# The first layer's loop of eight passes written out

**Profiler page.** One profiled execution on the slowest core, in us unless ns is written; L12 is line 12 of the kernel. 1 busy time (PEld: TensorE's weight loads), 2 busy tenths in 40 slices (PEclk: granted clock), 3 DMA queues, 4 the chain that ended last, 5 costly groups with the idle time before them and its releaser, 6 DMA issues. The chain is left out here.

```text
span 1944.2 us, 40411 instructions
## 1 busy us (share of the span) xinstructions
PE 1772.3 (91%) x11436; PEld 1197.1 (62%) x11436; DVE 1229.9 (63%) x3493; ACT 1014.0 (52%) x2406; POOL 395.2 (20%) x642
## 2 busy tenths in 40 slices
PE   5799999999999999999999986779999999999995
PEld 4566666666667667667666743346666566666663
DVE  3266776776766767777787664337776566665662
ACT  1245455455454555555545553346656566666662
POOL 6202131131131121221213111112211111211120
PEclk9799999999999999999999987799999999999997
DMA  4212222222232231232222223124443344443431
GB/s 160 60 29 67 78 70 55 73 78 58 62 86 50 64 95 46 69 88 51 72 78 71 62 82 95 32 70 109 110 125 103 97 111 111 107 126 100 113 98 44
DMA packets 170006, 158.23 MB, mean 81 GB/s; under 512 B 33692, under 2 KB 144168, under 8 KB 169768
## 3 DMA queue, kind: packets, MB, share of 16 engines
q1 hardware_dynamic: 159496, 135.39, 25.8%
q0 software_dynamic: 8960, 20.73, 4.8%
q10 hardware_dynamic: 1440, 0.75, 0.1%
HBM read 89.47 MB, written 58.12 MB: 76 GB/s over the span
## 5 line engine op out<-in xcount | busy, mean ns | idle before, releaser
L1018 ACT ACTIVATE prob<-sps 128x324 f32<-128x324 f32 (+1 forms) x1392 | 562.6, 441 | 373.7 <-PE sps L1440 293.8
L1287 DVE TENSOR_REDUCE mxh<-mps 108x1 f32<-108x324 f32 x1152 | 514.8, 487 | 243.3 <-PE mps L1480 239.5
L1480 PE MATMUL mps<-kpack,qpack 96*108 96x324 bf16 x1728 | 384.8, 292 | 29.2 <-PEq L138 11.0
L1440 PE MATMUL sps<-qpack,kpack 128*128 128x324 bf16 (+1 forms) x1344 | 367.4, 312 | 17.6 <-DMA qpack<-mT 6.7
L1480 PEld LDWEIGHTS mps<-kpack,qpack 96*108 96x108 bf16 x1728 | 212.6, 129 | 150.5 <-issue 45.9
L1461 PE MATMUL aps<-prob,v 128*32 128x324 f32 x2688 | 263.6, 458 | 1.7 <-issue 0.7
L1440 PEld LDWEIGHTS sps<-qpack,kpack 128*128 128x128 bf16 (+1 forms) x1344 | 144.7, 112 | 130.9 <-ACT prob L1018 69.0
L1419 PE MATMUL lin<-yT,w 128*128 128x324 f32 x576 | 185.4, 453 | 11.8 <-ACT g L917 9.8
L830 POOL DMA_DIRECT2D att_d<-av x128 | 68.4, 539 | 538.2 <-ACT av L1032 535.8
L1287 DVE TENSOR_REDUCE mxs<-mps 108x2 f32<-108x392 f32 x288 | 160.5, 557 | 15.3 <-PE mps L1480 12.3
L1419 PEld LDWEIGHTS lin<-yT,w 128*128 128x128 f32 x576 | 102.7, 192 | 58.7 <-issue 28.1
(11 more groups left out here) (161 smaller groups left out, 2487.0 us busy)
## 6 DMA issues: line engine op xcount, KB each, us to landing
qpack<-scr_q SPq DMA_DIRECT2D x96, 243.0 KB, 3.3
kpack<-scr_k SPq DMA_DIRECT2D x96, 121.5 KB, 3.4
scr_q<-piece SPq DMA_DIRECT2D x32, 243.0 KB, 2.9
scr_k<-piece SPq DMA_DIRECT2D x32, 243.0 KB, 3.4
kpack<-scr_k SPq DMA_DIRECT2D x96, 81.0 KB, 3.2
att_d<-av POOLq DMA_DIRECT2D x128, 60.8 KB, 2.4
bc<-rec_d SPq DMA_DIRECT2D x96, 81.0 KB
scr_q<-piece SPq DMA_DIRECT2D x32, 162.0 KB, 3.0
```

Source lines behind the costliest of these rows:

```text
L1018: nc.scalar.activation(prob[0:rows, slot, :], sps[0:rows, n % 2, 0:N], ACT.Exp, scale=SCALE).then_inc(att.exped.sem, 1)
L1287: nc.vector.tensor_reduce(dst, src, AX.X, ALU.max, negate=True).then_inc(att.mps.free["dve"].sem, 1)
L1440: mm(sps[0:rows, n % 2, 0:N], kpack[:, 4 * q + hd, k * att.rows:k * att.rows + rows], qpack[:, 4 * q + hd, :], start=True, stop=True).then ...
L1480: done = mm(bank[0:P, s * SC:s * SC + k1 - k0], qpack[0:6 * D, 4 * q + hd, t * P:(t + 1) * P], kpack[0:6 * D, 4 * q + hd, k0:k1], start=Tr ...
```

**Starting point.**

| | before |
|---|---|
| time, median of 3 | 1952.45 us (1947.51 to 1953.31) |
| profiled execution: its own time, its span | 1945.84 us, 1944.2 us |
| TensorE busy | 1772.3 us (91%) |
| VectorE busy | 1229.9 us (63%) |
| ScalarE busy | 1014.0 us (52%) |
| granted TensorE clock, mean | 0.957 |
| instructions in the profile | 40411 |
| instruction queues | 0.92 MB and 0.44 MB |

**Task.**

```python
h = _L0_tok_ref(x, L0_tok_W)                       # 16 x 196 patches -> 192
h = jnp.concatenate([h, txt], axis=1)              # 16 x 324 x 192
h = h + _L0_attn_ref(_layernorm(h), ...)           # rolled softmax, by Fourier matrices in the kernel
h = h + _L0_ffn_ref(_layernorm(h), ...)            # 192 -> 768 -> gelu -> 192
h = h + _L1_attn_ref(_layernorm(h), ...)           # 12 heads, 324 queries, 324 + 196 keys
h = h + _L1_ffn_ref(_layernorm(h), ...)            # mixture of experts with attention of its own
...
def _L1_attn_ref(x, sc_token, W_qkv, W_proj, b_proj):
    xt = jnp.concatenate([x, broadcast(sc_token)], axis=1)
    q, k, v = ...                                  # (xt @ W_qkv) by heads
    attn = softmax(einsum('bhqd,bhkd->bhqk', q, k) * scale)
    return einsum('bhqk,bhkd->bhqd', attn, v)[:, :N] @ W_proj + b_proj
def _L1_ffn_ref(x, ...):
    gate, idx = jax.lax.top_k(swapaxes(probs, 1, 2), cap)   # half of the tokens for each of 4 experts
    ...                                            # widths by expert, an attention, gelu, combine
```

**Change tried.** The passes 1 to 8 of the first loop are emitted one after the other, on every engine, with the pass number as a constant; the work in each pass and its order are as before. The second loop keeps its looped passes.

```diff
             for i in range(-2, 1):
                 run(i)
                 after.get(i, nothing)()
-            with eng.Fori(1, PICKED[0][0]) as i:
+            for i in range(1, PICKED[0][0]):
                 run(i)
             after.get(PICKED[0][0] - 1, nothing)()
             for i in range(PICKED[0][0], B - 1):
```

**Forecast.** TensorE, 91% busy over the span and over 95% inside the first layer's passes, was taken as the bound. Eight passes at 2.70 us each took 21.6 us off 1952.45 us, giving 1931 us, with 1924 to 1940 us in 8 cases of 10.

**After the run.** Run time went down by 0.96%.

| | before | after |
|---|---|---|
| time, median of 6 runs each | 1949.09 us (1944.94 to 1953.31) | 1932.57 us (1920.13 to 1938.77) |
| ratio of after to before, with its interval | | 0.9904 [0.9875, 0.9932] |
| profiled execution: time, span | 1945.84 us, 1944.2 us | 1920.13 us, 1918.3 us |
| TensorE busy | 1772.3 us | 1750.8 us |

A forecast was written before the change was run, and what follows sets the result against it.

The forecast's parts named there:

- A written pass saves 2.70 us, 21.6 us for eight, and the kernel takes 1931 us: First layer's eight looped passes, on TensorE's path: each written out saves 2.70 us, taking 21.6 us off 1952.45 us.
- the step that took the later, already written passes as a measure of the new ones: Reciprocal spacing in the trace: looped passes 71.64 us, later written ones 68.94 us, so a looped pass costs 2.70 us more.
- The wait shrinks from 1.73 to 1.57 us and the clock stays up: TensorE's wait for VectorE's split maxima before transposing them: written out, 1.57 us instead of 1.73 us, clock at 1.00.
- The selection: VectorE work in later written passes only; without its shift the wait might stay 1.73 us and the clock fall in some passes.
- a shorter chain on VectorE with constants in place of registers: VectorE's chain before TensorE's transposes: written out, it should be as short as in the later passes, whose wait is 1.57 us.
- The clock is nearly all of it, 2.6 of 2.70 us: Behind TensorE's wait in looped passes: lower granted clock loses 1.7 us in one pass, 3.4 us in another, on average 2.6 us.
- New code must be brought in, and TensorE waits for it: Rival: seven more passes of code cost an assumed 3.5 us each, ending at 1959 us; slower by over 0.3%: 0.03.
- The jump back does not make the difference: End of a looped pass: the jump falls some time after the reciprocal; one wait shortly before it makes the 2.70 us difference.

**Why the prediction was right, and which term was too large.**

The main cause is TensorE's clock. In the looped passes TensorE stood idle for 1.73 us, waiting for VectorE's split of the row maxima, and in all eight of them its granted clock then fell to the lower of its two levels for some microseconds. With the passes written out this wait was 1.57 us, and in the profiled execution the clock stayed at 1.00 in all eight. The eight periods went from 572.9 to 550.7 us, all of it in TensorE's busy time, its idle time being 25.5 and 25.6 us. Two thirds to three quarters of this gain are the clock; the rest is what the loop itself costs. Two kernels with the loop left in place show that the clock matters. With the wait filled with spare multiplications the clock held, and the kernel took 1935.01 us against 1946.43 us before, although TensorE had more to do. With that wait shortened to 0.57 us, by holding back one GpSimd sum, the clock held as well, and the kernel took 1930.39 us against 1947.55 us before, a ratio of 0.9909 beside 0.9904 for the loop written out.

- A written pass saves 2.70 us, 21.6 us for eight, and the kernel takes 1931 us: in the trace a pass saved 22.2 / 8 = 2.77 us, in a second trace (572.9 - 552.0) / 8 = 2.61 us, and the median is 1932.57 us. The saving of a pass held, and so did the step that took the later, already written passes as a measure of the new ones: 68.84 us a pass, where those had 68.94 us. That the time came out within 2 us is partly luck. The sum started from 1952.45 us, a median of three, where six runs have 1949.09 us, and between the medians of six the gain was 16.5 us, not 21.6 us; in later runs of the same two kernels it was 21.8 us (1946.43 to 1924.61 us).
- The wait shrinks from 1.73 to 1.57 us and the clock stays up, although these passes have no selection on VectorE: both held. The selection was not what kept the later passes fast. The reason given, a shorter chain on VectorE with constants in place of registers, holds only in part. VectorE reaches the last subtraction of the split equally soon in both (0.58 and 0.57 us after TensorE's last work ahead of the wait). GpSimd's sum beside it starts 0.12 us later in the loop, and the subtraction, which ends with the sum, takes 1.33 us there and 1.22 us in a written pass.
- The clock is nearly all of it, 2.6 of 2.70 us: this term was too large. It averaged one short and one long stretch below full clock, where the eight passes had five short ones and three long, and it took all of such a stretch as lost, though TensorE also waits in it. All eight together withheld 18.7 us, 2.3 us a pass. Two pairs of kernels give estimates of what that was worth. With the wait filled in both, so that both ran at a clock of 1.00, TensorE was busy for 549.35 us in the eight looped periods and 543.59 us in the written ones. These 5.8 us belong to the loop, which leaves 22.35 - 5.8 = 16.6 us or 2.1 us a pass for the clock. With the loop's wait shortened, its busy time fell from 547.41 to 532.86 us, 14.6 us or 1.8 us a pass, as the clock held. So the clock was worth 1.8 to 2.1 us a pass, and the loop itself 0.7 to 1.0 us, where the sum had left it 0.1 us.
- New code must be brought in, and TensorE waits for it: this did not happen. The instruction queues moved 0.58 MB more, and TensorE's idle time in the passes did not grow.
- The jump back does not make the difference: matched instruction by instruction, with the wait filled in both and both at full clock, the looped pass falls behind the written one in steps of at most 0.12 us spread over the pass, with no larger step anywhere that a jump could account for. The Trainium skill, in "Runtime: NRT & Kernel Launch", section "Instruction fetch mechanics", says that a taken branch can force a fetch before execution goes on and that this is one reason to unroll fully. The 0.7 to 1.0 us in a pass is all that these traces leave for such a stall and for the registers together.

What stays open is why the clock falls behind one wait and not behind another. With 1.73 us in the loop it fell in 8 passes of 8; with the wait stretched to 1.97 us in written passes it fell in 5 of 8, and the kernel took 1935.14 us; with 1.57 us it fell in one of the 13 written passes of a second trace of the kernel after, and in none of the first; and it fell once in the five written passes that kept such a wait in the kernel whose looped waits were filled. Among the written passes a shorter wait makes a fall rarer; that its length alone decides is refuted by the three passes that survived 1.97 us. Why GpSimd's sum comes later in the loop was not tested, and the spread of the kernel after, 1920 to 1939 us, was not explained either.

The Trainium skill, in "TensorE: Matmul & The Clock Gate", section "HAM oscillation — how this bites in real kernels", describes a wait that comes back in each iteration and puts the clock down each time; the looped passes agree in that, eight falls in eight passes. The waits of that section's example are for a DMA and last about 3 to 5 us by its figures; here waits of 1.73 us were enough.

**What to carry to other kernels.**

Before unrolling a loop for its overhead, compare a looped and a written pass at equal granted clock: here two thirds to three quarters of the gain (14.6 to 16.6 of 22.2 us) were the clock behind one wait, and moving one GpSimd instruction in the loop gave about the same time without seven more passes of code. Where TensorE is over 90% busy, its few longest idle gaps deserve a look at the clock behind them, because a fall cost about 2 us here, and behind a gap that was 0.16 us shorter it seldom came. A small VectorE instruction that takes several times its usual duration is worth a look at what GpSimd does beside it.

**What the hardware showed that was not expected.**

A VectorE subtraction of 108x12 elements with both inputs in SBUF takes 0.17 us, but 1.22 us in the written and 1.33 us in the looped passes when GpSimd's 1.40 us sum of two tensors in SBUF starts just ahead of it, and it ends 0.02 or 0.03 us after the sum; with the sum held back it took 0.17 us in all eight looped passes. The delay did not vanish but moved: three normalising instructions then took 1.88 us beside the sum, where they had taken 0.94 us. The Trainium skill, in "SBUF — State Buffer", section "SBUF: two separate sides", states that VectorE's instructions with two SBUF inputs and GpSimd's share a pair of ports that one of them holds for a whole instruction; the 1.33 and the 0.17 us agree with that. Not every row does: beside GpSimd's operation on 108x3 elements, also with two SBUF inputs and recorded as 0.88 us (from 361.96 us in pass 3 of before), VectorE's first subtraction, at 362.49 us, took its usual 0.17 us.
